# First layer of a four-layer kernel: a new order of work on every engine, constants moved behind the first norm, one small exponential ahead of the loop

**Profile.** The page is one execution under the profiler, slowest core; times in us unless marked ns, Lnnn a source line. Parts: engine busy times, 40 slices in busy tenths (PEclk is TensorE's granted clock), DMA queues, the critical chain, the costliest instruction groups (busy, mean ns, idle before and its releaser), DMA issues. The chain is left out here.

```text
span 1373.7 us, 31155 instructions
## 1 busy us (share of the span) xinstructions
PE 1246.0 (91%) x10866; PEld 1011.5 (74%) x10866; DVE 942.0 (69%) x1843; ACT 837.2 (61%) x2494; POOL 497.7 (36%) x490
## 2 busy tenths in 40 slices
PE   3788999898998749999999999999999999995997
PEld 2667777787787648888888888888888888882554
DVE  2777978879787566666666766666666666662554
ACT  2688877887886545555555555555655556552453
POOL 2455555445544103333333333333333333342000
PEclk9899999999999979999999999999999999997999
DMA  8000000000000020000000000000000000000100
GB/s 312 9 14 20 10 21 8 11 11 16 5 13 1 1 77 1 2 9 1 2 9 0 8 0 0 9 0 0 8 0 9 0 0 1 1 1 26 46 31 31
DMA packets 18547, 24.96 MB, mean 18 GB/s; under 512 B 1360, under 2 KB 16912, under 8 KB 18064
## 3 DMA queue, kind: packets, MB, share of 16 engines
q1 hardware_dynamic: 18448, 23.77, 5.1%
HBM read 21.67 MB, written 2.10 MB: 17 GB/s over the span
## 5 line engine op out<-in xcount | busy, mean ns | idle before, releaser
L1192 POOL TENSOR_TENSOR prob<-prob,l_z_inv 128x512 f32<-128x512 f32 x256 | 261.0, 1040 | 457.1 <-DVE l_z_inv L1433 457.1
L1352 ACT ACTIVATE prob<-psum,l_neg_max 128x256 f32<-128x256 f32 x512 | 235.6, 473 | 245.9 <-DVE l_neg_max L1427 231.9
L741 ACT ACTIVATE ring_e<-ring_e,neg_max 128x128 f32<-128x128 f32 x512 | 164.7, 410 | 15.1 <-DVE neg_max L906 15.0
L1427 DVE TENSOR_REDUCE l_neg_max<-psum 128x2 f32<-128x512 f32 x256 | 164.0, 682 | 10.6 <-PE psum L1246 10.6
L1258 PEld LDWEIGHTS psum<-ident,prob 128*128 128x128 f32 x1024 | 109.8, 141 | 49.0 <-issue 45.4
L1274 PE MATMUL psum<-pT,vs 128*64 128x256 f32 x1024 | 138.8, 391 | 6.7 <-DVE aTl L1443 6.5
L1258 PE MATMUL psum<-ident,prob 128*128 128x128 f32 x1024 | 140.0, 280 | 0.0
L1438 DVE COPY pT<-psum 128x512 f32<-128x512 f32 x128 | 88.2, 689 | 51.1 <-PE psum L1258 51.0
L448 POOL TENSOR_TENSOR ring_e<-ring_e,cross_add 128x512 f32<-128x512 f32 x64 | 83.2, 1308 | 95.2 <-DVE ring_e L901 95.2
L448 POOL TENSOR_TENSOR ring_e<-ring_e,self_add 128x512 f32<-128x512 f32 x64 | 85.4, 1348 | 81.5 <-DVE ring_e L901 80.8
L1443 DVE TENSOR_TENSOR aTl<-psum,aTh 128x256 fp32r<-128x256 f32 x128 | 54.4, 425 | 73.9 <-ACT aTh L1367 73.9
(11 more groups left out here) (197 smaller groups left out, 3226.9 us busy)
## 6 DMA issues: line engine op xcount, KB each, us to landing
wz_raw<-wz_in SPq DMA_DIRECT2D x2, 1536.0 KB, 14.4
x_in<-x SPq DMA_DIRECT2D x8, 256.0 KB, 2.8
cT<-ctxT SPq DMA_DIRECT2D x8, 256.0 KB, 2.9
w<-w_in SPq DMA_DIRECT2D x2, 1024.0 KB, 11.6
l_ub<-ctx_in SPq DMA_DIRECT2D x8, 256.0 KB, 2.7
cg<-ctx_in SPq DMA_DIRECT2D x4, 512.0 KB, 3.7
out<-fin SPq DMA_DIRECT2D x4, 512.0 KB, 2.8
wi_raw<-wi_in SPq DMA_DIRECT2D x1, 1536.0 KB, 17.2
```

Of the source, the lines that this page charges most:

```text
L741: last = nc.scalar.activation(e, e, ACT.Exp, bias=neg_max[:, n % RE, h:h + 1])
L1192: pool.tensor_tensor(e, e, z_inv[:, t % RE, h, :].unsqueeze(2).broadcast_to([P, 2, D]), ALU.mult)\
L1352: last = nc.scalar.activation(prob[:, t % RE, h, qt * D:(qt + 1) * D], score_bank[h][:, qt * D:(qt + 1) * D], ACT.Exp, bias=neg_max[:, t % ...
L1427: nc.vector.tensor_reduce(neg_max[:, t % RE, h, :], score_bank[h].rearrange("p (t c) -> p t c", t=2), AX.X, ALU.max, negate=True).then_inc ...
```

**Old kernel.**

| what | before |
|---|---|
| median time | 1376.34 us |
| profiled execution, its own time | 1375.4 us |
| its span in the profile | 1373.7 us |
| PE busy over the span | 1246.0 us (91%) |
| DVE busy | 942.0 us (69%) |
| ACT busy | 837.2 us (61%) |
| POOL busy | 497.7 us (36%) |
| mean granted PE clock | 0.972 |

**Task.**

```python
def layer0(x, enc, ltor_mask, cross_mask, ...):       # H = 256, 16 heads of 16
    q, k, v = split(layernorm(x, ln1_s, ln1_b) @ w_qkv + b_qkv, 3)
    x = x + merge(attention(q, k, v, ltor_mask)) @ w_ao + b_ao
    q = layernorm(x, ln2_s, ln2_b) @ w_q + b_q
    k, v = split(enc @ w_kv + b_kv, 2)
    x = x + merge(attention(q, k, v, cross_mask)) @ w_co + b_co
    return x + gelu(layernorm(x, ln3_s, ln3_b) @ w1 + b1) @ w2 + b2

def attention(q, k, v, mask):
    s = q @ k.T / sqrt(16)
    s = s * mask - 10000.0 * (1.0 - mask)
    return softmax(s) @ v
```

**Patch.** On DVE, constants() is called behind the first normalise and no longer behind the first statistics. ACT runs one exponential of 128x1 elements before its loop. The stages in body() of POOL, PE, ACT and DVE are put in another order; some move over the border of a body (sums 8 becomes sums -8 of the next body, multiply 0 becomes multiply 16 of the body before, gated 2 of pair -4 becomes that of pair -5). Empty lines are left out of the diff.

```diff
@@ -200,6 +200,7 @@
         rstd = sb("rstd", [P, 3, NB])
         eps = sb("eps", [P, NB])
         first_stat = sb("first_stat", [P, 1])
+        first_act = sb("first_act", [P, 1])
         head_rows = sb("head_rows", [P, 8])
         parity = sb("parity", [P, 2])
         bq_scaled = sb("bq_scaled", [P, 2, 2, 2])
@@ -458,16 +459,16 @@
                 units(add_mask, 5)
+                units(add_mask, 6)
+                units(add_mask, 7)
+                units(add_mask, 8)
                 pairs(add_bias, -3, 1, x_co, x_1, "bco", "co")
-                units(add_mask, 6)
-                units(add_mask, 7)
-                units(add_mask, 8)
                 units(add_mask, 9)
                 pairs(add_bias, -1, 0, x_ao, x_in, "bao", "o")
                 pairs(inverse_std, -2, 1)
                 units(add_mask, 10)
@@ -485,8 +486,8 @@
                 units(add_mask, 16)
+                units(add_mask, 17)
                 pairs(inverse_std, -3, 2)
-                units(add_mask, 17)
             bodies(pool, body)
@@ -624,6 +625,7 @@
             def body(j, g):
                 units, pairs = stages(j, g)
+                units(sums, -8)
                 units(turn, -3)
                 pairs(linear, -3, "cv")
@@ -633,56 +635,55 @@
                 pairs(linear, -1, "q")
                 units(turn, -1)
                 units(scores, 4)
                 pairs(linear, -1, "k")
+                units(turn, 0)
                 pairs(linear, -4, "T2")
-                units(turn, 0)
+                units(times_v, -4)
                 units(sums, -4)
-                units(times_v, -4)
                 units(turn, 1)
                 pairs(linear, -4, "f0")
                 units(turn, 2)
                 pairs(linear, -5, "y1")
                 units(turn, 3)
                 units(scores, 8)
                 pairs(linear, -4, "f1")
                 units(turn, 4)
+                units(times_v, 0)
                 units(sums, 0)
-                units(times_v, 0)
                 units(turn, 5)
                 pairs(linear, -2, "o")
+                units(turn, 6)
                 pairs(linear, -2, "ck")
-                units(turn, 6)
                 pairs(linear, -4, "f2")
                 units(turn, 7)
                 units(scores, 12)
+                units(turn, 8)
                 pairs(linear, -2, "T1")
-                units(turn, 8)
+                units(times_v, 4)
                 units(sums, 4)
-                units(times_v, 4)
                 units(turn, 9)
                 pairs(linear, -4, "f3")
                 pairs(linear, -2, "cq")
                 units(turn, 10)
                 pairs(linear, -1, "v")
                 units(turn, 11)
                 units(scores, 16)
                 pairs(linear, -3, "co")
+                units(turn, 12)
                 pairs(linear, 0, "T0")
-                units(turn, 12)
-                units(sums, 8)
                 units(times_v, 8)
             pe.wait_ge(consts_made, 1)
@@ -753,17 +754,17 @@
                 units(exponentials, -3)
                 units(copy_turned, -4)
                 pairs(read, -1, "T0")
                 units(exponentials, -2)
                 units(copy_turned, -3)
                 units(exponentials, -1)
                 units(copy_turned, -2)
-                pairs(read, -1, "q")
                 units(exponentials, 0)
                 units(copy_turned, -1)
+                pairs(read, -1, "q")
                 units(exponentials, 1)
                 units(copy_turned, 0)
@@ -775,32 +776,32 @@
                 units(exponentials, 3)
                 units(copy_turned, 2)
                 pairs(hidden, -4, 0)
                 units(exponentials, 4)
                 units(copy_turned, 3)
                 pairs(tanh, -4, 0)
                 units(exponentials, 5)
                 units(copy_turned, 4)
-                pairs(hidden, -4, 1)
                 units(exponentials, 6)
                 units(copy_turned, 5)
+                pairs(hidden, -4, 1)
                 units(exponentials, 7)
                 units(copy_turned, 6)
                 pairs(read, -2, "ck")
                 units(exponentials, 8)
                 units(copy_turned, 7)
                 pairs(hidden, -4, 2)
+                pairs(tanh, -4, 1)
                 units(exponentials, 9)
                 units(copy_turned, 8)
-                pairs(tanh, -4, 1)
                 pairs(read, -2, "T1")
                 units(exponentials, 10)
                 units(copy_turned, 9)
                 pairs(hidden, -4, 3)
@@ -811,9 +812,11 @@
                 pairs(tanh, -4, 2)
                 units(exponentials, 12)
+                pairs(tanh, -4, 3)
                 units(copy_turned, 11)
-                pairs(tanh, -4, 3)
+            act.wait_ge(head_rows_made, 3)
+            nc.scalar.activation(first_act[:, :], eps[:, 0:1], ACT.Exp)
             act.wait_ge(w_cols, 16)
             bodies(act, body)
@@ -837,6 +840,8 @@
                     last = nc.vector.tensor_scalar(ln[k][:, b, :], src[:, b, :], mean_var[:, k, b, 0:1],
                                                    rstd[:, k, b:b + 1], ALU.subtract, ALU.mult)
                 last.then_inc(ln_done[k].sem, 1)
+                if p == 0 and k == 0:
+                    constants()
             def read_out(name, ins, g):
                 ins.then_inc(lin_out[PLACE[name][0]].sem, counts(name, g))
@@ -945,8 +950,6 @@
             def first_statistics(i, p):
                 dve.wait_ge(*input_in.at(i))
                 statistics(i, 0, x_in)
-                if p == 0:
-                    constants()
             def cross_addend(i, p):
                 dve.wait_ge(*cross_mask_in.at(i))
@@ -957,84 +960,84 @@
             def body(j, g):
                 units, pairs = stages(j, g)
-                units(multiply, 0)
+                pairs(gated, -5, 2)
                 pairs(gated, -5, 3)
+                units(multiply, 1)
+                units(multiply, 2)
+                units(maxima, -1)
                 pairs(add_product, -4, "co", x_2, x_co, 1)
-                units(maxima, -1)
-                units(multiply, 1)
                 pairs(spread_values, -3, "cv", 1, "bcv")
-                units(multiply, 2)
+                units(maxima, 0)
                 units(invert, -8)
-                units(maxima, 0)
-                pairs(normalise, -4, 2, x_2)
                 units(multiply, 3)
                 units(divide, -8)
                 units(maxima, 1)
+                pairs(normalise, -4, 2, x_2)
                 pairs(output, -5, 0)
                 units(maxima, 2)
                 units(multiply, 4)
-                units(maxima, 3)
                 units(multiply, 5)
                 units(multiply, 6)
+                units(maxima, 3)
+                units(maxima, 4)
                 units(invert, -4)
-                units(maxima, 4)
                 units(multiply, 7)
+                units(divide, -4)
+                units(maxima, 5)
                 pairs(polynomial, -4, 0)
-                units(divide, -4)
+                pairs(output, -5, 1)
                 pairs(argument, -4, 0)
-                units(maxima, 5)
-                pairs(output, -5, 1)
                 units(maxima, 6)
                 units(multiply, 8)
-                units(maxima, 7)
+                pairs(gated, -4, 0)
                 units(multiply, 9)
                 units(multiply, 10)
+                units(maxima, 7)
+                units(maxima, 8)
                 units(invert, 0)
+                units(multiply, 11)
                 pairs(add_product, -2, "o", x_1, x_ao, 0)
-                units(maxima, 8)
-                units(multiply, 11)
                 units(divide, 0)
+                pairs(polynomial, -4, 1)
                 units(maxima, 9)
-                pairs(gated, -4, 0)
-                pairs(polynomial, -4, 1)
+                pairs(argument, -4, 1)
                 pairs(normalise, -2, 1, x_1)
                 units(maxima, 10)
                 units(multiply, 12)
-                pairs(argument, -4, 1)
+                units(multiply, 13)
+                units(multiply, 14)
                 units(maxima, 11)
-                units(multiply, 13)
+                pairs(first_statistics, 0)
                 pairs(gated, -4, 1)
-                pairs(first_statistics, 0)
-                units(multiply, 14)
+                units(maxima, 12)
                 units(invert, 4)
-                units(maxima, 12)
+                units(multiply, 15)
                 pairs(polynomial, -4, 2)
-                units(multiply, 15)
                 units(divide, 4)
                 pairs(argument, -4, 2)
+                pairs(polynomial, -4, 3)
                 units(maxima, 13)
-                pairs(polynomial, -4, 3)
+                pairs(cross_addend, -2)
+                pairs(argument, -4, 3)
                 pairs(normalise, 0, 0, x_in)
```

(6 more changed lines are left out.)

**Forecast.** PE was busy 91% of the span, so the prediction sought the gain in PE's idle time. It summed 1376.3 - 6.5 (start) - 3 (loop) = 1366.8 us and predicted 1367 us, between 1357 and 1374 in 8 of 10 cases.

**Effect.**

| what | before | after |
|---|---|---|
| median time, 6 runs each | 1375.9 us | 1354.58 us |
| span in the profile | 1373.7 us | 1352.9 us |
| PE busy | 1246.0 us (91%) | 1239.4 us (92%) |
| q of the first pair starts on PE | 19.04 us | 11.76 us |
| statistics of the second pair start | 35.13 us | 35.07 us |

A forecast was written before the change was run, and what follows sets the result against it.

The forecast's parts named there:

- The start: First pair's chain: normalise can start at 8.45 us instead of 14.74, q at about 12.5 instead of 19.04; 6.5 us gained.
- the assumption that the shift would stay: After the first pair: later weights land in time, so the 6.5 us gained at the start are kept.
- The loop: Running loop: the new order fills perhaps a third of PE's 11.0 us ln waits; counted as 3 us gained.
- The strongest way to the other side: Eight bodies: delayed divide, gated or q's read-out makes PE wait elsewhere, 1.5 us a body, 12 lost, 1382 us; slower 0.10.

**Why the prediction was wrong.**

The direction was right; the size was not. 9.5 us were forecast, 21.3 measured, and the two terms of the sum missed in opposite ways. The main cause of what was measured lies in the loop: PE waited 2.5 to 2.6 us for normalise of the second norm in five bodies, and behind each of these waits its clock fell to half for 3.4 us. The new order removed both.

**The start, 6.5 us forecast: the mechanism was right, and the assumption that the shift would stay was wrong.** The forecast was that normalise of the first pair starts sooner, once the constants and the table load are out of its way, and that all later work moves with it. Normalise did start as soon as rstd was there, the table load did leave the path, and q started at 11.76 us in place of 19.04. I had held q back to 12.5 for its weights; they were there. But the next pair's x_in is loaded only when the first pair has released its buffer, and by then 4.6 MB of the second layer's weights, issued from 11.6 us on, stood in the same queue. The load was issued 7.5 us sooner and landed no sooner: 11.0 us from issue to landing in place of 3.1, and the second pair's statistics started at 35.07 against 35.13 us. With the start alone changed the kernel took 1376.6 us, beside 1374.9 for the kernel before. With that load moved ahead of the 4.6 MB the changed kernel took 1347.5 us in place of 1354.6, and the layer's first output came 5.3 us sooner, so most of the gain at the start can be had and was hidden by the wait for this load. The other 1.8 of these 7.1 us lie behind the first output and were not taken apart. The Trainium skill, "DMA: Bandwidth & Descriptors", section "Queues, rings and completion order", says that each DMA engine consumes the descriptors of a ring in ring order; the trace agrees, with 11.0 us from issue to landing for this load, where the median of the eight x_in loads is 2.9 us.

**The loop, 3 us forecast: the mis-sized term, about 21 us measured, and the main cause.** The prediction saw that ln was PE's longest wait, 11.0 us between 200 and 440 us, and took a third of it as fillable. About 21 us are what is left of the 21.3 if the start gives nothing, as it did in the kernel before. Two things were missed.

First, the waits for ln between 200 and 440 us were one place of one norm, and nearly wholly avoidable, and three more of them, of 1.9, 1.2 and 2.5 us, stood ahead of 200 us. Between rstd of the second norm and its transposes DVE ran gated 0, a polynomial and the normalise itself, 3.9 us in all, and PE waited 2.5 to 2.6 us in five bodies. The new order takes gated 0 out ahead, starts the polynomial before rstd is there, and puts one more unit's turn on PE in front of the transposes; the wait becomes 0.2 us. Three moves that do only this to gated 0, the normalise and the transposes, in the old kernel, gave 17.0 us (1359.2 against 1376.2; 15.8 by the ratio of 0.9885). Two of the parts alone do little: the transposes later on PE gave 4.1 us, and normalise ahead of gated 0 gave 0.3 us, not clear of noise, because ACT then waited for gated 0 and PE for ACT's copy, 2.0 us again. Put back alone into the changed kernel, gated 0 cost 6.1 us.

Second, the gap cost more than itself. Behind it the granted clock of PE fell to half for 3.4 us, that is from 2.4 to 1.2 GHz. In a run with the transposes moved later, a body without a fall took 52.9 us and its neighbours with one 54.5 and 54.4: 1.5 to 1.6 us for a fall. The mean clock of 0.97 in the stretches of the kernel before showed it, and the prediction did not read it. The Trainium skill, "TensorE: Matmul & The Clock Gate", section "Part 1: The HAM clock gate", says that the clock is set by how busy PE has been lately and that idle time throttles it; the traces agree: in the loop the falls came behind waits of 1.9 to 2.6 us, and where the wait for ln was 0.2 us (the change) or 1.6 us (gated 0 put back) none came.

The sum now closes: 2.4 us of wait and 1.6 us of clock are the 4.0 us by which a body got shorter (54.9 to 50.9). Both stood in five bodies of the kernel before, which makes 20 of the 21.3 us. The layer's first output came 5.8 us sooner and its last one 21.8; of the 16.0 us between, about 15 came over the first four of the seven pairs that follow the first. The 4 to 5 us by which the three moves fall short of the whole lie in the rest of the new order (52.1 us a body against 50.9) and were not isolated by a run. In the traces, the kernel with the three moves has PE wait 0.6 us in four bodies for ACT's ring_g, 2.4 us in all, and the changed kernel has no such wait there.

**The strongest way to the other side**, that a later divide, gated or read-out would make PE wait elsewhere, did not come in the change itself: cqT's wait stayed at 5.5 us, and the wait for ACT's copy rose only from 0.8 to 2.0 us between 200 and 440 us. It is what came when normalise was moved ahead of gated 0 in the old kernel.

**What stays open.** With the transposes moved later the clock fell behind four of five waits of 1.9 to 2.0 us, and after the change one wait of 2.1 us for cqT came without a fall; no run here settles what decides it. gated 0 was not taken out of the stretch without the other two moves, and x_in was not moved ahead of the weights without the early start. That the start alone ended 0.1% slower rather than equal was not isolated either; its trace shows PE waiting 8.1 us ahead of the second pair's transposes in place of 0.6, a mean clock of 0.65 between 25 and 50 us in place of 0.80, and a first output 1.6 us later.

**What to carry to other kernels.**

A wait that comes once in a body at one place is worth up to its full length times the bodies in which it stands, if no other wait takes its place, and the granted clock of the stretches around it tells whether it costs more than that. List all that one engine does between the producer and the waiting matmuls, and ask of each item who waits for it: where two are urgent, moving one past the other only renames the wait, and one of them has to leave the stretch. And a chain started earlier gains only if the next load it triggers is not queued behind something that nobody needs yet.

**What was not expected of the hardware.**

- In the loop one wait of PE was enough for a fall of its clock to half: all five waits of 2.5 to 2.6 us of the kernel before had one behind them, and four of the five of 1.9 to 2.0 us when the transposes came later. It lasted 3.4 us each time and cost about 1.6 us.
- The same DVE instruction took very different times. In the kernel before, the polynomial (128x512) took 0.41 us at 270.62 us, where GpSimd was idle, and 1.49 us at 258.93, where GpSimd ran add_mask beside it; all five that took 1.49 us had GpSimd at work for their whole length. The two parts of a normalise took 0.72 us at 274.37, where GpSimd was idle, and 1.67 us at 260.34, where it added a bias. The Trainium skill, "SBUF — State Buffer", section "Who interferes with whom", names a port pair that VectorE's tensor_scalar can share with GpSimd, one of the two then waiting for the other; the longer durations beside GpSimd's work agree with it, and no run here isolates it.
